# A kernel with a fixed order of work on one core: indirect transfers tied to attention's score tiles, experts' blocks at another spacing

## The chip, the cores and the metric

The kernel runs on one core of a Trainium2 chip. The time is the device time of one execution in microseconds, the median of several runs. Before the change it is 1869.07 us (three runs, 1868.53 to 1869.78). One execution was profiled; it took 1872.38 us, and its trace has a span of 1871.1 us.

## What is computed

Two layers act on 4096 tokens of 128 features (4 sequences of 1024). Layer 0 is a linear recurrence (RWKV-6) plus a mixture of experts. Layer 1, in which the change lies, adds two branches to its input: causal attention with 16 query heads of 8 features and one shared key and value head, and two rounds ("loops") of a mixture of 8 experts, each token going to the best two.

```python
att = einsum('bhtd,bsd->bhts', q, k) * scale       # 16 heads, T = 1024, causal
y = einsum('bhts,bsd->bthd', softmax(att), v)
for _ in range(2):                                 # experts
    z_norm = rmsnorm(z, norm_w)
    scores = softmax(z_norm @ router_w)            # top 2 of 8, weights renormalised
    z = z + sum_e cw[:, e] * (silu(z_norm @ w1[e]) * (z_norm @ w3[e])) @ w2[e]
```

## The kernel before

Layer 1 begins at about 829 us of the trace. Each engine runs a fixed list of instructions. The list is made by `merge`: several streams (attention's maxima, attention's sums, attention's output, routing, experts) each name a *place*, a number on a planned time line, for their next step, and the step with the lowest place comes next on that engine. Places set nothing but the order; what an instruction waits for at run time is semaphores.

Attention works in 16 tasks (a sequence and 4 heads). It has two passes. The first makes the scores and takes the maximum of each row (TensorE L1573, VectorE L1603 and L1607). The second makes the scores again with the maximum subtracted (L1676, and the mask L1680 on the diagonal), ScalarE takes the exponential (L1700), and TensorE multiplies by the values into `ax_sums` (L1657, four heads for every two tiles). A *wide tile* here is one use of the two double PSUM banks `wide0` and `wide1`: 24 for the maxima of a task ("max tile"), 24 for its sums ("sum tile"), and one turn of the maxima, 784 in all. `SPEED` says how many units of place a task takes; tasks of the first pass run two ahead of the second. When the four heads' sums are complete VectorE copies them out (L1712, `ax_y`), and the next task's first L1657 waits for that copy. The output of a quarter or half sequence follows (L1735, L1760, L1762, L1741, L1776, L1747, L1767).

The experts work in four phases: two loops, each over two halves ("groups") of the tokens. A phase has routing (VectorE, a chain of small steps, from `ROUTE`), a *scatter* of the 2 x 16 token tiles to the slots of their experts in HBM (32 indirect transfers on GpSimd, L2046, from `SCATTER`), 39 *blocks* of 128 slots (from `BLOCKS`, spaced by `STEP`), and a *gather* of the results to the tokens (32 indirect transfers, L2060, from `COMBINE`), added to `zt` by VectorE in four chunks of eight transfers (L2231, L2236). `GATHER` is the distance in place between two indirect transfers. A block takes the rows of its slots from HBM (SyncE, L2088), turns them on TensorE (L2146), multiplies by w1 (L2124) and w3 (L2135), passes through ScalarE (L2183, L2194) and VectorE (L2212, L2219), and multiplies by w2 (L2155); SyncE stores the result (L2097) and loads each block's weights (384 KB, L2077). The first row load of a phase waits for all 32 scatters of that phase, the first gather for all 39 stored results. SyncE's list is in order too.

At the end VectorE adds both branches (L2252) and SyncE writes the output (L2104).

## Time and profile before

| | |
|---|---|
| median of 3 runs | 1869.07 us (1868.53 to 1869.78) |
| profiled execution | 1872.38 us, span 1871.1 us |
| TensorE busy | 1541.5 us (82%) |
| VectorE busy | 1200.0 us (64%) |
| ScalarE busy | 905.7 us (48%) |
| GpSimd busy | 377.4 us (20%) |
| GpSimd's queue | 8192 packets, 16.79 MB, 3.3% of 16 engines |
| SyncE's queue | 130528 packets, 158.02 MB, 27.8% |

Busy time is the time in which an engine executes, as a share of the span. A busy TensorE is not one at its peak: the profile also gives the clock granted to it, of which it shows two levels, 2.4 GHz (shown as 1.00) and 1.2 GHz (0.50). An idle time is put down to what ended it; it matters only on the path that sets the end.

### The profile page before, as it was taken

The numbers are of one execution on the slowest core, as the hardware profiler recorded it, in microseconds if no ns is written. First come the engines' busy times: TensorE is split into PE (matmuls) and PEld (weight loads), VectorE is DVE, ScalarE is ACT, GpSimd is POOL, SyncE is SP. The second block draws the span as 40 slices with busy tenths as digits, with TensorE's granted clock in tenths as the row PEclk, the third lists the DMA queues.
The fourth block names the chain that finished last, engine by engine and source line by source line (L and its number), as shares of the span: only waits on it lengthen the run. The fifth ranks groups of instructions, "written<-read, shape, count | busy, mean of one in ns | idle before, by whom it ended". The sixth has DMA issues, their size and how long they took to land.

```text
span 1871.1 us, 29138 instructions
## 1 busy us (share of the span) xinstructions
PE 1541.5 (82%) x10580; PEld 728.8 (39%) x10580; DVE 1200.0 (64%) x3023; ACT 905.7 (48%) x1429; POOL 377.4 (20%) x349
## 2 busy tenths in 40 slices
PE   5679898988989897735688988898888898889994
PEld 2233233333423322312234444455454544444442
DVE  3675677669467733868765656776667666686523
ACT  1246566656656665411344544554454455435562
POOL 4002111112211111000550000605115060230005
PEclk8869998988889898865579989978999889999997
DMA  6112222212122221330223433534344244453332
GB/s 210 31 57 69 73 89 75 73 60 96 62 73 84 77 76 68 91 96 6 88 84 117 120 101 88 151 93 132 117 110 134 86 141 117 129 139 103 113 92 63
DMA packets 139006, 177.08 MB, mean 95 GB/s; under 512 B 18768, under 2 KB 93136, under 8 KB 138608
## 3 DMA queue, kind: packets, MB, share of 16 engines
q1 hardware_dynamic: 130528, 158.02, 27.8%
q0 software_dynamic: 8192, 16.79, 3.3%
q8 instruction: 85, 1.39, 0.3%
q14 instruction: 57, 0.47, 0.1%
q10 hardware_dynamic: 144, 0.40, 0.1%
HBM read 133.34 MB, written 41.81 MB: 94 GB/s over the span
## 4 chain that ended last, share of the span: by engine, by line
PE 37%; DVE 13%; issue 4%; ACT 3%; POOL 2%; DMA 2%; SPq 1%; ACTq 0%; DVEq 0%
PE ax_sums L1657 7%; PE sh_bank L2124 6%; PE wide L1573 5%; PE wide L1676 4%; PE sh_bank L2135 4%; PE sh_bank L2155 4%; DVE am_top L1607 4%; DVE wide L1603 3%; ACT ax_prob L1700 2%; PE wide L1680 2%; POOL x L2060 2%; PE sh_bank L1857 1%; PE sh_bank L2146 1%; DMA m_rows<-slot_tokens 1%; PE sh_bank L1735 1%
## 5 line engine op out<-in xcount | busy, mean ns | idle before, releaser
L1700 ACT ACTIVATE ax_prob<-wide 128x1024 f32<-128x1024 f32 (+3 forms) x384 | 309.8, 810 | 323.7 <-PE wide L1680 228.5
L509 ACT ACTIVATE m_act_h<-m_up,const 128x1024 f32<-128x1024 f32 x256 | 278.3, 1112 | 204.1 <-PE m_up L469 203.4
L1603 DVE CUSTOM_DVE_ANT_0 wide<-wide,const 128x384 f32<-128x384 f32 (+3 forms) x512 | 241.6, 514 | 109.8 <-PE wide L1573 108.1
L1607 DVE TENSOR_REDUCE am_top<-wide 128x2 f32<-128x1024 f32 x128 | 156.8, 1225 | 135.3 <-PE wide L1573 135.0
L2060 POOL DMA_INDIRECT x<-slot_results,mr_slots x128 | 123.4, 964 | 532.2 <-issue 270.8
L1573 PE MATMUL wide<-al_ks,al_qs 48*128 48x512 bf16 (+3 forms) x768 | 142.3, 369 | 100.5 <-DVE am_top L1607 40.6
L555 POOL TENSOR_TENSOR m_prod<-m_prod 128x512 f32<-128x512 f32 x64 | 89.2, 1396 | 516.3 <-DVE m_prod L525 516.3
L2046 POOL DMA_INDIRECT slot_tokens<-mr_zn,mr_slots x128 | 123.1, 962 | 343.7 <-DVE mr_slots L2002 305.9
L1657 PE MATMUL ax_sums<-ax_prob,al_vs 128*32 128x512 f32 (+3 forms) x1536 | 176.5, 534 | 0.0
L469 PE MATMUL m_up<-m_terms,w1s 96*128 96x512 bf16 x512 | 159.6, 410 | 12.8 <-ACT m_act_h L509 12.7
L486 PE MATMUL m_sums<-m_act_h,const 128*32 128x512 f32 x1024 | 147.0, 649 | 27.0 <-DVE m_prod L525 20.5
L525 DVE SCALAR_TENSOR_TENSOR m_prod<-m_sums,const,m_share 128x512 f32<-128x512 f32 x128 | 94.8, 742 | 96.8 <-PE m_sums L486 95.5
L1676 PE MATMUL wide<-al_qs,al_ks 51*128 51x512 bf16 (+3 forms) x768 | 136.0, 351 | 17.1 <-ACT ax_prob L1700 14.7
L2124 PE MATMUL sh_bank<-m_tok,m_wt 128*128 128x128 f32 x624 | 131.2, 319 | 17.4 <-issue 12.1
L2135 PE MATMUL sh_bank<-m_tok,m_wt 128*128 128x128 f32 x624 | 125.4, 309 | 7.9 <-DVE m_act L2212 7.8
L2124 PEld LDWEIGHTS sh_bank<-m_tok,m_wt 128*128 128x128 f32 x624 | 92.0, 201 | 74.9 <-issue 72.7
L1573 PEld LDWEIGHTS wide<-al_ks,al_qs 48*128 48x128 bf16 x768 | 37.6, 95 | 207.1 <-issue 58.6
L2135 PEld LDWEIGHTS sh_bank<-m_tok,m_wt 128*128 128x128 f32 x624 | 91.6, 200 | 49.3 <-issue 36.3
L2155 PE MATMUL sh_bank<-m_wt,m_hid 128*128 128x128 f32 x624 | 103.9, 292 | 0.7 <-DVE m_hid L2219 0.7
L2194 ACT ACTIVATE m_act<-sh_bank 128x256 f32<-128x256 f32 x156 | 59.6, 382 | 91.1 <-PE sh_bank L2124 90.8
L2212 DVE SCALAR_TENSOR_TENSOR m_act<-m_act,sh_bank 128x256 f32<-128x256 f32 x156 | 64.9, 416 | 57.9 <-ACT m_act L2194 57.7
L469 PEld LDWEIGHTS m_up<-m_terms,w1s 96*128 96x128 bf16 x512 | 37.7, 101 | 162.9 <-issue 97.1
(293 smaller groups left out, 2268.5 us busy)
## 6 DMA issues: line engine op xcount, KB each, us to landing
m_wt<-in_experts SPq DMA_DIRECT2D x156, 384.0 KB, 3.1
m_share<-shares SPq DMA_DIRECT2D x128, 256.0 KB
m_rows<-slot_tokens SPq DMA_DIRECT2D x156, 64.0 KB
slot_results<-m_y SPq DMA_DIRECT2D x156, 64.0 KB
stack<-mp_part SPq DMA_DIRECT2D x48, 128.0 KB
m_terms<-stack SPq DMA_DIRECT2D x64, 96.0 KB, 2.0
qstack<-ap_qpart SPq DMA_DIRECT2D x48, 128.0 KB, 2.3
al_qs<-qstack SPq DMA_DIRECT2D x32, 192.0 KB, 3.5
```

The lines of the kernel that those rows point to most:

```text
L469: p = E.matmul(self.up[u][:, j, :], self.w1s[:, (4 * half + ep) * P:(4 * half + ep + 1) * P], self.terms[:, q % slots, :], start=True, sto ...
L509: A.activation(self.act_h[:, slot, :, :], self.up[u][:, :, :], ACT.Gelu, bias=self.w("b1", 4 * half + ep, 4 * half + ep + 1)).then_inc(sel ...
L1573: p = E.matmul(wide.bank("max", i, m)[:, x, 0:n], *self.keys_queries(i, blk, a, x, seg, n), start=True, stop=True)
L1603: p = V.tensor_tensor_reduce(wide.bank("max", i, m)[:, x, 0:n], wide.bank("max", i, m)[:, x, 0:n], self.w("later_s", TILE - n, TILE), -1.0 ...
L1607: V.tensor_reduce(dst, wide.bank("max", i, m)[:, :, 0:n], AX, ALU.max, negate=True).then_inc(*wide.empties("max", i, m))
L1657: p = E.matmul(self.sums[VW * h:VW * h + VW, off:TILE], self.loads.vs[:, b % 2, blk, :], self.prob[:, g % 3, h, off:TILE], start=blk == 0, ...
L1676: p = E.matmul(wide.bank("sum", i, u)[:, x, off:TILE], self.loads.ks[rows, b % 2, blk * CH:(blk + 1) * CH], self.loads.qs[rows, i % self.l ...
L1700: A.activation(self.prob[:, g % 3, 2 * a:2 * a + 2, off:TILE], wide.bank("sum", i, u)[:, :, off:TILE], ACT.Exp, scale=SCALE).then_inc(*wid ...
L2060: G.indirect_dma_start(self.back[q % 2][:, n, m, :], None, self.results[ph], bass.IndirectOffsetOnAxis(ap=self.route.slots[g][n][:, c * NC ...
L2124: p = E.matmul(bank[:, f * BLOCK:(f + 1) * BLOCK], self.wt[n % 4][:, f * P:(f + 1) * P], self.tok[n % 2][:, :], start=True, stop=True)
L2135: p = E.matmul(bank[:, f * BLOCK:(f + 1) * BLOCK], self.wt[n % 4][:, MF + f * P:MF + (f + 1) * P], self.tok[n % 2][:, :], start=True, stop ...
L2155: p = E.matmul(shared.bank("y", ph, b)[:, 0:HID], self.hid[n % 2][:, f * BLOCK:(f + 1) * BLOCK], self.wt[n % 4][:, 2 * MF + f * HID:2 * MF ...
```

## The change

The five constants of the plan become others, and each indirect transfer gets one more wait: it may start only when as many wide tiles have been filled by TensorE as have a place in front of its own. The spacing of indirect transfers goes from 1.25 to 2.0 units of place, that of blocks from 4.78 to 4.4, the first block from place 84 to 108, the second routing from 45 to 68, and a task of attention beside blocks takes 55.5 units instead of 53. What is computed stays the same.

```diff
--- before.py
+++ after.py
@@ -1193,6 +1193,10 @@
     def empties(self, *key):
         return self.taken[self.number[key] % len(self.banks)], 1
 
+    def in_front(self, place):
+
+        return sum(at < place for at in self.place.values())
+
     def within(self, *key):
 
         following = self.order[self.number[key] + 1] if self.number[key] + 1 < len(self.order) else None
@@ -1367,12 +1371,12 @@
 BLOCK = 128
 NBLK = 2 * GT * CH // BLOCK + ME - 1
 PHASES = [(loop, g) for loop in range(2) for g in range(GROUPS)]
-GATHER = 1.25
-STEP = 4.78
+GATHER = 2.0
+STEP = 4.4
 MOVED = GATHER * 2 * GT
-BLOCKS = [84.0 + (STEP * NBLK + 3.0) * ph for ph in range(len(PHASES))]
+BLOCKS = [108.0 + (STEP * NBLK + 3.0) * ph for ph in range(len(PHASES))]
 COMBINE = [start + STEP * NBLK + 4.5 for start in BLOCKS]
-ROUTE = [0.0, 45.0] + [COMBINE[ph] + MOVED + 4.0 for ph in range(len(PHASES) - GROUPS)]
+ROUTE = [0.0, 68.0] + [COMBINE[ph] + MOVED + 4.0 for ph in range(len(PHASES) - GROUPS)]
 SCATTER = [start + 38.0 for start in ROUTE]
 COMBINED = [c + MOVED + 3.0 for c in COMBINE]
 
@@ -1384,7 +1388,7 @@
 
 
 
-SPEED = [(0.0, 26.0), (52.0, 40.0), (BLOCKS[0], 53.0), (BLOCKS[-1] + STEP * NBLK, 34.0)]
+SPEED = [(0.0, 26.0), (52.0, 40.0), (BLOCKS[0], 55.5), (BLOCKS[-1] + STEP * NBLK, 34.0)]
 
 LEAD = 2
 
@@ -2034,26 +2038,30 @@
 
 
 
-    def gpsimd_scatter(self):
+    def gpsimd_scatter(self, wide):
         G, g_ = self.k.nc.gpsimd, self.k.pool
         for ph, (loop, g) in enumerate(PHASES):
             for i in range(GT):
                 for n in range(2):
-                    yield SCATTER[ph] + GATHER * (2 * i + n)
+                    here = SCATTER[ph] + GATHER * (2 * i + n)
+                    yield here
+                    g_.wait_ge(wide.filled, wide.in_front(here))
                     g_.wait_ge(self.blanked, 16 * GROUPS)
                     g_.wait_ge(self.route.step, ROUTE_STEPS * (ph + 1))
                     g_.wait_ge(self.route.zn_made, GC * (ph + 1))
                     G.indirect_dma_start(self.tokens[g], bass.IndirectOffsetOnAxis(ap=self.route.slots[g][n][:, i:i + 1], axis=0),
                                          self.route.zn[g][:, i, :], None).then_inc(self.scattered[ph], 16)
 
-    def gpsimd_gather(self):
+    def gpsimd_gather(self, wide):
         G, g_ = self.k.nc.gpsimd, self.k.pool
         for ph, (loop, g) in enumerate(PHASES):
             for c in range(GC):
                 q = GC * ph + c
                 for n in range(2):
                     for m in range(NC):
-                        yield COMBINE[ph] + GATHER * (2 * NC * c + NC * n + m)
+                        here = COMBINE[ph] + GATHER * (2 * NC * c + NC * n + m)
+                        yield here
+                        g_.wait_ge(wide.filled, wide.in_front(here))
                         for x in range(2):
                             g_.wait_ge(self.y_stored[x], 16 * ((NBLK * (ph + 1) + 1 - x) // 2))
                         g_.wait_ge(self.combined, q - 1)
@@ -2391,7 +2399,7 @@
             merge(prep.gpsimd(), moe0.gpsimd(), ordered=True)
             k.meet(q, 2)
             k.meet(q, 3)
-            merge(experts.gpsimd_scatter(), experts.gpsimd_gather(), ordered=True)
+            merge(experts.gpsimd_scatter(wide), experts.gpsimd_gather(wide), ordered=True)
 
         sync_program()
         tensor_program()
```

The places are compared with one another only, so the order of the work shows what moved. TensorE, at the first block of the first phase. Before, its first L2146 stands behind 87 wide tiles (67 max, 18 sum, 2 turns):

```order
L1676 MATMUL wide<-al_qs,al_ks 128x512 x2
L1680 MATMUL wide<-bf_earlier_t,bf_ident 128x128 x2
L1657 MATMUL ax_sums<-ax_prob,al_vs 32x512 x4
L1573 MATMUL wide<-al_ks,al_qs 128x512 x2
L2146 MATMUL sh_bank<-shared,m_rows 128x128
L1676 MATMUL wide<-al_qs,al_ks 128x384 x2
L1680 MATMUL wide<-bf_earlier_t,bf_ident 128x128 x2
L1573 MATMUL wide<-al_ks,al_qs 128x384 x2
L2124 MATMUL sh_bank<-m_tok,m_wt 128x128 x2
L1676 MATMUL wide<-al_qs,al_ks 128x384 x2
L1680 MATMUL wide<-bf_earlier_t,bf_ident 128x128 x2
L1657 MATMUL ax_sums<-ax_prob,al_vs 32x512 x4
L2135 MATMUL sh_bank<-m_tok,m_wt 128x128 x2
```

After (L2154 is the former L2146, L2132 the former L2124, L1577 and L1680 the max and the sum tile), it stands behind 117 (81 max, 33 sum, 3 turns):

```order
L1661 MATMUL ax_sums<-ax_prob,al_vs 32x256 x4
L1577 MATMUL wide<-al_ks,al_qs 128x512 x2
L1680 MATMUL wide<-al_qs,al_ks 128x512 x2
L2154 MATMUL sh_bank<-shared,m_rows 128x128
L1577 MATMUL wide<-al_ks,al_qs 128x128 x2
L1680 MATMUL wide<-al_qs,al_ks 128x512 x2
L2132 MATMUL sh_bank<-m_tok,m_wt 128x128
L1661 MATMUL ax_sums<-ax_prob,al_vs 32x128 x4
L2132 MATMUL sh_bank<-m_tok,m_wt 128x128
L1577 MATMUL wide<-al_ks,al_qs 128x512 x2
L2143 MATMUL sh_bank<-m_tok,m_wt 128x128 x2
```

The first block moved behind 14 max tiles, 15 sum tiles and a turn. Between the first block and the last the count goes from 317 max, 343 sum and 14 turns to 302, 302 and 12.

TensorE again, at the last block's last matmul (L2155 before, L2163 after). Before, 23 wide tiles follow it, all of the sums:

```order
L1657 MATMUL ax_sums<-ax_prob,al_vs 32x256 x4
L1676 MATMUL wide<-al_qs,al_ks 128x512 x2
L1680 MATMUL wide<-bf_earlier_t,bf_ident 128x128 x2
L2155 MATMUL sh_bank<-m_wt,m_hid 128x128 x2
L1676 MATMUL wide<-al_qs,al_ks 128x512 x2
L1680 MATMUL wide<-bf_earlier_t,bf_ident 128x128 x2
L1657 MATMUL ax_sums<-ax_prob,al_vs 32x128 x4
```

After, 51 follow, 49 of them sum tiles (the other two are a max tile and a turn):

```order
L1577 MATMUL wide<-al_ks,al_qs 128x512 x2
L1680 MATMUL wide<-al_qs,al_ks 128x128 x2
L1684 MATMUL wide<-bf_earlier_t,bf_ident 128x128 x2
L2163 MATMUL sh_bank<-m_wt,m_hid 128x128 x2
L1577 MATMUL wide<-al_ks,al_qs 128x512 x2
L1680 MATMUL wide<-al_qs,al_ks 128x128 x2
L1684 MATMUL wide<-bf_earlier_t,bf_ident 128x128 x2
L1661 MATMUL ax_sums<-ax_prob,al_vs 32x256 x4
L1680 MATMUL wide<-al_qs,al_ks 128x512 x2
L1684 MATMUL wide<-bf_earlier_t,bf_ident 128x128 x2
L1680 MATMUL wide<-al_qs,al_ks 128x512 x2
```

So 26 more sum tiles, a max tile and a turn stand behind the blocks: task 14's sums are now there as well as task 15's. The first gather of the last phase has its place three tiles behind this point, the last gather three tiles in front of the end of the list; its wait asks for 781 filled tiles of 784.

VectorE, at the end: the copies of the sums (L1712 before, L1716 after) and the chunks of the last gather (L2231 and L2236 before, L2239 and L2244 after). Before:

```order
L1712 COPY ax_y<-ax_sums 128x512 x2
L2231 SCALAR_TENSOR_TENSOR zt<-x,mr_share,zt 128x128 x4
L2236 SCALAR_TENSOR_TENSOR zt<-x,mr_share,zt 128x128 x4
L1760 RECIPROCAL ao_inverse<-sh_bank 128x16
L1762 TENSOR_TENSOR ao_scaled<-sh_bank,ao_inverse 128x128
L2252 TENSOR_TENSOR zt<-zt,xt 128x512
```

After:

```order
L1716 COPY ax_y<-ax_sums 128x512
L2239 SCALAR_TENSOR_TENSOR zt<-x,mr_share,zt 128x128 x4
L2244 SCALAR_TENSOR_TENSOR zt<-x,mr_share,zt 128x128 x4
L2260 TENSOR_TENSOR zt<-zt,xt 128x512
L2239 SCALAR_TENSOR_TENSOR zt<-x,mr_share,zt 128x128 x4
L2244 SCALAR_TENSOR_TENSOR zt<-x,mr_share,zt 128x128 x4
L1716 COPY ax_y<-ax_sums 128x512
L2260 TENSOR_TENSOR zt<-zt,xt 128x512
L1716 COPY ax_y<-ax_sums 128x512
```

The copy of task 14's second half (the second L1716 shown) moved from in front of the first chunk of the gather to behind its second chunk.

## Rows read from the trace of the kernel before

**Rows 1.** Busy time by stage of layer 1: start and two parts of it, phases, end.

```profile
core 0: us, PE busy (x) PEld busy (x) DVE busy (x) ACT busy (x) POOL busy (x), PEclk, DMA share, GB/s
829.00:951.00 122.00, 75.25 (x359) 30.38 (x359) 98.27 (x333) 29.71 (x43) 34.24 (x36) 0.53 0.14 42
910.00:920.00 10.00, 9.09 (x67) 6.35 (x64) 3.76 (x15) 2.54 (x5) 7.56 (x9) 0.78 0.33 94
930.00:950.00 20.00, 16.58 (x74) 3.42 (x70) 12.93 (x41) 8.19 (x8) 2.62 (x3) 0.50 0.13 46
951.00:1615.00 664.00, 584.39 (x4141) 324.01 (x4139) 435.29 (x1311) 315.90 (x639) 150.46 (x157) 0.93 0.40 116
1615.00:1814.00 199.00, 176.03 (x1314) 98.63 (x1314) 118.10 (x337) 100.83 (x205) 30.87 (x32) 0.98 0.42 120
1841.00:1871.10 30.10, 7.13 (x28) 5.74 (x28) 12.00 (x37) 0.60 (x1) 14.38 (x15) 0.55 0.22 61
```

**Rows 2.** Timeline of TensorE before the first block: start, duration, line.

```profile
932.29 1.94 PE L1657 MATMUL ax_sums<-ax_prob,al_vs 128*32 128x512 f32 x8
...
937.98 1.93 PE L1657 MATMUL ax_sums<-ax_prob,al_vs 128*32 128x512 f32 x8
...
942.60 1.93 PE L1657 MATMUL ax_sums<-ax_prob,al_vs 128*32 128x512 f32 x8
```

**Rows 3.** Waits from 829 to 951: total us, times, longest.

```profile
PE wide L1573 <- DVE am_top L1607: 17.0, 17, 1.4
```

**Rows 4.** Timeline of TensorE from the last block to its last sum tile.

```profile
1814.08 0.39 PE L1676 MATMUL wide<-al_qs,al_ks 51*128 51x512 bf16 x2
...
1814.52 0.66 PE L2155 MATMUL sh_bank<-m_wt,m_hid 128*128 128x128 f32 x4
...
1825.43 0.66 PE L1735 MATMUL sh_bank<-shared,ax_y 128*128 128x128 f32 x4
...
1833.27 0.66 PE L1735 MATMUL sh_bank<-shared,ax_y 128*128 128x128 f32 x4 [0.97 <-DVE ao_scaled L1762]
...
1838.06 1.16 PE L1747 MATMUL sh_bank<-const,ao_turned 128*128 128x128 f32 x8
...
1839.90 1.06 PE L1657 MATMUL ax_sums<-ax_prob,al_vs 128*32 128x256 f32 x16
```

**Rows 5.** Timeline of TensorE, a max tile at full clock and what follows.

```profile
1168.51 0.39 PE L1573 MATMUL wide<-al_ks,al_qs 48*128 48x512 bf16 x2
1168.83 0.33 PE L2146 MATMUL sh_bank<-shared,m_rows 128*128 128x128 f32 x1
```

**Rows 6.** Chain of waits at the end: start, duration, piece.

```profile
1813.09 1.53 DMA slot_results<-m_y
...
1819.23 0.94 POOL x L2060
...
1857.45 0.94 POOL x L2060
1858.70 2.49 DMA x<-slot_results,mr_slots
```

**Rows 7.** Timeline of VectorE at the end.

```profile
1840.64 1.14 DVE L2231 SCALAR_TENSOR_TENSOR zt<-x,mr_share,zt 128x128 f32<-128x128 f32 x4 [5.36 <-DMA x<-slot_results,mr_slots]
...
1844.07 0.68 DVE L1712 COPY ax_y<-ax_sums 128x512 f32<-128x512 f32 x1
...
1863.60 0.29 DVE L1762 TENSOR_TENSOR ao_scaled<-sh_bank,ao_inverse 128x128 f32<-128x128 f32 x1
```

**Rows 8.** Timeline of TensorE around a late row load, and the chain there.

```profile
1102.88 0.33 PE L2146 MATMUL sh_bank<-shared,m_rows 128*128 128x128 f32 x1 [1.44 <-DMA m_rows<-slot_tokens]
...
1112.03 0.61 PE L1573 MATMUL wide<-al_ks,al_qs 48*128 48x512 bf16 x2
...
1098.52 4.31 DMA m_rows<-slot_tokens
```

**Rows 9.** Waits of TensorE for row loads, 951 to 1165.

```profile
PE sh_bank L2146 <- DMA m_rows<-slot_tokens: 3.4, 3, 1.8
```

## Prediction

> **What bounds the kernel now.** I read the windows by stage first, then the waits and the timeline of TensorE in each stage, then the chain at the end. The windows of layer 1 [rows 1] show three kinds of stretch. From 829 to 951 us there are no blocks: TensorE is busy 75 of 122 us at a granted clock of 0.53, VectorE 98 of 122. In the four phases, 951 to 1615 and 1615 to 1814, TensorE is busy 584.4 + 176.0 = 760.4 of 863 us at 0.93 and 0.98 and the others are not near their limit: TensorE bounds. Then come 27 us of sum tiles alone, and 30.1 us in which TensorE is busy 7.1: the chain there [rows 6] runs through GpSimd, whose 32 gathers start at 1819.23 and follow one another every 1.27 us up to the last at 1858.70 ((1858.70 - 1819.23) / 31), while the attention's last sum tile ended at 1840.96 [rows 4]. So the end is set by gathers that begin only after the last block, and each tile of attention that stands behind the last block fills a time that is now empty.
>
> The change leaves the work the same and moves it: 14 max, 15 sum tiles and a turn out of the phases to in front of the first block, 26 sum tiles, one max tile and a turn behind the last one. The phases lose 15 max, 41 sum tiles and 2 turns. What counts is what a tile costs in each place.
>
> **Price of a tile.** A sum tile without blocks beside it: task 15's sums run from 1814.08 to 1840.96 [rows 4], 26.9 us. In it lie one L2155 (0.6), the output of a half sequence (four L1735 of 0.6, one L1741, not shown, of as much, L1747 of 1.1, together 4.1) and 0.97 us idle before the fourth L1735. 26.9 - 0.6 - 4.1 - 1.0 = 21.2 us for 24 tiles, 0.88 each. A max tile of 512 columns at full clock: 1168.83 - 1168.51 = 0.32 [rows 5]; over the widths of a task (352 columns on average) I estimate 0.27. In front of the first block, where the clock is at its lower level: from the L1657 at 932.29 to that at 942.60 are eight tiles, half max and half sum, in 10.3 us [rows 2], 1.29 each with routing's two small products of about 1.1 us among them; the second half alone, 937.98 to 942.60, gives 1.15. I take 1.15.
>
> **1. Start, +32.** 29 tiles x 1.15 = 33.4, and 0.3 for the turn. Against it: the second routing moves from behind 43 tiles to behind 70. Its VectorE steps left the stretch in which VectorE was full (98 of 122 us busy, and 17.0 us of TensorE waiting for L1607 alone [rows 1, 3]) for one in which it has slack, worth about 2. So +32. Ends: +37 (1.3 each), +17 (the tiles' price at full clock, (0.88 + 0.27) / 2 = 0.58).
>
> **2. Phases, -44.** 41 x 0.88 + 15 x 0.27 + 2 x 0.3 = 40.7 us of tiles leave them. Only 760.4 of 863 us there are busy; if the idle time and the loss by clock go with the work, the saving is 40.7 x 863 / 760.4 = 46.2. I take 44, ends -40 and -47. The blocks' own chain (L2146, L2183, L2124, L2194, L2212, L2135, L2219, L2155) gets no shorter; blocks stood nearly as densely in the last phase already (39 in 199 us with 148 tiles between them, now about 154), so I see no new bound from it.
>
> **3. Scatter beside its phase, +2.5.** In the third and fourth phase the last scatter is now held until 422 (576) tiles are filled, and the first L2146 stands behind 426 (580). In the first two there are eight tiles and a hundred between. A transfer by GpSimd lands 2.49 us after its start [rows 6], the row load takes 1.5 (like the result store in rows 6) to 4.3 us [rows 8]: 4.0 to 6.8 us, against four tiles and parts of a block, some 3.5 to 4.5 us. So TensorE waits 0 to 3 us, twice; SyncE is held too, with the next weights and row loads behind it, but these are a block or more ahead. Taken +2.5, ends 0 and +6.
>
> **4. Row loads, 0.** In the first phase TensorE waited 3 times, 3.4 us, for row loads [rows 9], while the second scatter ran at full rate beside them. Spread over twice the time, these should go: -3. But a row load has its turn on SyncE right behind the store of the block three before it, 6.05 units of place ahead of its L2146 (7.25 less 1.2) where it was 6.81. A unit has lasted 863 / 754.7 = 1.14 us and would last 819 / 695.4 = 1.18, so its lead goes from 7.8 to 7.1 us, less what ScalarE and SyncE lag; and a late one took 4.31 [rows 8]. I charge +3 for that. Ends -4 and +15 (rival B). The Trainium skill, page "DMA: Bandwidth & Descriptors", section "SWDGE vs HWDGE vs iDMA", says that GpSimd's and SyncE's transfers use different queues inside each DMA engine, which it serves in turn. By that the spread helps each row and weight load in all the six other scatters and gathers as well; but TensorE's idle time in the phases is mostly not for rows (3.4 us in the first, of 79.6 idle in the first three together), so it would add nothing to the sum.
>
> **5. Tiles behind the last block, +23.5.** 26 x 0.88 + 0.3 + 0.3. Ends 21 and 26.
>
> **6. The copy behind the gather's chunks, +1.** Let T be the last block's L2155 (1814.52 before [rows 4]). The first gather still starts at T + 4.7 [rows 6], the 16th at T + 4.7 + 15 x 1.27 = T + 23.8 (the places of the new waits are passed earlier), it lands at T + 26.3, its chunk takes 2.2 us of VectorE (L2231 1.14 [rows 7] and as much for L2236), the copy 0.7: T + 29.2. Task 15's first L1657 waits for this copy; TensorE reaches it after 31 tiles, T + 0.6 + 26.5 = T + 27.1. It waits 2.1 us, where 0.97 us of waiting goes [rows 4]. +1, ends 0 and +6.
>
> **7. The end, -19.** Now 1871.1 - 1840.96 = 30.1 us lie behind the last L1657. After, the last gather has its turn at 781 filled tiles, some 4 us ahead of the last L1657, lands 2.5 us later and is added before the sums are complete: the end hangs on attention's output. Copy 0.7 (instead of at 1844.07 [rows 7]), four L1735 2.4 and the last L1760 and L1762 0.6, then what now follows the last L1762, 1871.1 - 1863.89 = 7.2 [rows 7]: 10.9, with small waits 11. -19, ends -16 and -20.
>
> **Sum.** 32 - 44 + 2.5 + 0 + 23.5 + 1 - 19 = -4 us. On the profiled execution (span 1871.1, time 1872.4) that is 1868.4; the median of the runs lies 3.3 us below the profiled execution, so 1869.07 - 4 = **1865 us**. About 0.2% (3.7 us) is what a measurement of this kernel can tell from no change.
>
> **Rivals.** A: the start runs at full clock. Tiles stand densely for 65 tiles in a row, and now routing's products stand nearer the first block. For it: from 910 to 920 TensorE was busy 9.1 of 10 us and had the full clock for a part of it (0.78 on average). Against it: from 930 to 950, at the same mix, it was busy 16.6 of 20 us and stayed at the lower level all the time [rows 1]. Then a tile costs some 0.8 instead of 1.15, also a few of those that stood there before: -10 to -14, 1853. The Trainium skill, page "TensorE: Matmul & The Clock Gate", section "What's actually happening", says the throttled clock is the default and activity releases it; the mean of 0.53 in the stretch agrees, but whether this mix is activity enough only the run shows. Nothing of the sum rests on that.
>
> B: slower. Row loads come late in the phases. Place: L2146. Price: in rows 8 TensorE was idle 1.44 us for one and then worked at the lower clock (an L1573 at 1112.03 takes 0.61 where 0.39 is its time at full clock [rows 5]), about 10 us, which costs 5: 6.5 us each. It decides from where the load's 4.3 us exceed its lead, 7.1 us less the lags, that is when SyncE and ScalarE are 2.8 us late. Two to three more such events in four phases: +13 to +19 on the sum, 1881. For it: three waits in the first phase, at a lead that was longer. Against: the middle of the phases has few of them, and the last phase, as dense as all will be, ran at a clock of 0.98.
>
> C: the spread gives more than I count. The chunks of the gather and routing fell together on VectorE; drawn apart they leave fewer waits in the phases. It has no row of its own to price it by; if the granted clock of the first 664 us of the phases (0.93) came a quarter of the way to the last phase's 0.98 [rows 1], that would be 664 x 0.0125 / 0.93 = 9 us: 1856.
>
> D: the work is moved and nothing won: the start costs 1.3 a tile and the copy's wait 6: +4 + 5, 1874.
>
> **Chances.** The sum 0.46 (its own range 1858 to 1872), A 0.13, C 0.09, B 0.18, D 0.14. Of the sum's 0.46, 0.23 is below 1865.3, 0.21 within 0.2%, 0.02 above. D gives 0.03 to no change and 0.11 to slower. Faster by over 0.2%: 0.23 + 0.22 = 0.45; within: 0.24; slower: 0.02 + 0.18 + 0.11 = 0.31. The range reaches into A, C and B: 1851 to 1880.
>
> **What would show it.** Step 1: the first L2146 at about 983 instead of 950, and the granted clock between 951 and 983. Step 2: the last L2155 about 9 us earlier, near 1805. Step 3: a wait of L2146 for `m_rows` at the first block of the third and fourth phase. Step 4: its waits elsewhere, and lower clock behind them. Step 6: a wait of L1657 for `ax_y` some 29 us behind the last L2155. Step 7: 11 us between the last L1657 and the end, with gathers ended before it. I am wrong if the phases shorten by less than 35 us or more than 55, or if the end of the chain is still GpSimd's.

## Result: 1.9% slower, where 0.2% faster was forecast

The changed kernel takes 1906.94 us (median of 10 runs, 1900.18 to 1919.44), the kernel before 1874.1 beside it (10 runs, 1864.77 to 1888.08): ratio 1.0187, 95% interval 1.015 to 1.0223. Forecast was 1865, 1851 to 1880. The profiled execution took 1917.72 us, with a span of 1916.4 and a mean granted clock of 0.855 (before 0.881). In what follows, one run each of e12 and e13 that took over 1.5% more than the fastest run of its kernel is left out of the ratios and means.

The windows of the changed kernel, cut where its stages now end, answer to [rows 1]. Columns are stretch, length, busy time of TensorE, its weight loads, VectorE, ScalarE and GpSimd, each with its instructions, granted clock, DMA share, GB/s.

```profile
835.90:986.60 150.70, 98.71 (x500) 35.56 (x500) 115.73 (x387) 38.87 (x57) 31.01 (x33) 0.53 0.11 31
986.60:1638.40 651.80, 567.95 (x3856) 319.97 (x3854) 402.36 (x1203) 298.23 (x610) 152.50 (x160) 0.90 0.41 118
1638.40:1844.00 205.60, 185.14 (x1274) 104.56 (x1272) 129.80 (x380) 92.72 (x195) 30.38 (x32) 0.91 0.41 118
1844.00:1903.40 59.40, 52.90 (x403) 16.04 (x403) 17.57 (x53) 37.50 (x51) 30.21 (x32) 0.83 0.18 47
1903.40:1916.40 13.00, 5.91 (x28) 4.92 (x28) 5.93 (x19) 0.60 (x1) 0.00 (x0) 0.64 0.14 42
```

The start and the end did what was forecast. The phases did not: their clock is 0.90 and 0.91 where it was 0.93 and 0.98 [rows 1], and the tiles behind the last block have 0.83. I cut both traces at the first L2146 (L2154 now), the last product of a block and the last L1657 (L1661 now), and added up the time at the lower clock and TensorE's idle time in each stage:

```
                      before                    after           difference
                  us   low clock  idle     us   low clock  idle      us
layer 0        828.9     200      155    835.9     222      154      +7.0
start          121.4     115       47    150.7     140       52     +29.3
phases         864.9     102      103    857.4     162      104      -7.5
tiles behind    25.8       0        2     59.4      20        7     +33.6
end             30.1      27       23     13.0       9        7     -17.1
span          1871.1                    1916.4                      +45.3
```

The code of layer 0 is the same in both; its length differed between 826 and 841 us over the nineteen kernels that were profiled, so 7 of the 45 us belong to the execution and not to the change.

TensorE's waits in the phases of the changed kernel (engine, line, what ended the wait: total us, times, longest), to be set beside the same list of the kernel before:

```profile
PE sh_bank L2154 <- DVE m_act L2220: 17.8, 20, 2.2
PE wide L1577 <- DVE am_top L1611: 16.5, 30, 1.6
PE sh_bank L2132 <- issue: 10.7, 21, 1.4
...
PE sh_bank L2143 <- DVE m_act L2220: 8.2, 9, 2.1
```

and of the kernel before:

```profile
PE wide L1573 <- DVE am_top L1607: 23.5, 42, 1.1
...
PE sh_bank L2124 <- issue: 12.1, 21, 1.3
...
PE sh_bank L2135 <- DVE m_act L2212: 7.8, 7, 2.4
PE sh_bank L2146 <- DVE m_act L2212: 4.7, 8, 0.9
PE sh_bank L2146 <- DMA m_rows<-slot_tokens: 4.4, 5, 1.8
```

The idle time as a whole is the same, 103 and 104 us, but it lies elsewhere. The turn of the next block's rows (L2146, now L2154) takes the PSUM bank that the first product of the block before filled, and this bank comes free when VectorE has read it (L2212, now L2220). Of this wait there were 4.7 us in eight pieces, and there are 17.8 us in twenty, up to 2.2 long. One of them, first TensorE, then VectorE (start, duration, engine, line; in brackets the idle time ahead and what ended it), then the windows of the time before, behind and after that:

```profile
1286.44 0.28 PE L1684 MATMUL wide<-bf_earlier_t,bf_ident 128*128 128x128 bf16 x2
1288.53 0.30 PE L2154 MATMUL sh_bank<-shared,m_rows 128*128 128x128 f32 x1 [1.80 <-DVE m_act L2220]
...
1290.39 0.63 PE L2132 MATMUL sh_bank<-m_tok,m_wt 128*128 128x128 f32 x2
```

```profile
1286.02 0.25 DVE L1887 RECIPROCAL mr_rstd<-mr_rstd 128x16 f32<-128x16 f32 x1 [1.21 <-ACT mr_rstd L1828]
1286.83 1.23 DVE L1611 TENSOR_REDUCE am_top<-wide 128x2 f32<-128x1024 f32 x1 [0.56 <-PE wide L1684]
1287.97 0.41 DVE L2220 SCALAR_TENSOR_TENSOR m_act<-m_act,sh_bank 128x256 f32<-128x256 f32 x1
```

```profile
1279.00:1289.00 10.00, 6.89 (x51) 3.79 (x49) 8.24 (x19) 7.12 (x14) 0.00 (x0) 1.00 0.22 61
1289.00:1295.50 6.50, 6.16 (x32) 4.26 (x30) 5.74 (x21) 1.95 (x5) 0.00 (x0) 0.51 0.24 71
1295.50:1306.00 10.50, 9.41 (x83) 7.46 (x82) 2.89 (x15) 4.89 (x11) 0.00 (x0) 0.98 0.34 101
```

L2220 stands in VectorE's list behind the 1.23 us reduce of a max tile. It ends at 1288.38, TensorE goes on at 1288.53, and from 1289 to 1295.5 the granted clock is at its lower level, though TensorE is then busy 6.16 of 6.5 us. In the clock record of the phases there are 22 such falls; at eleven the longest gap just before is one in front of L2154 (ten of these gaps end with L2220). In the kernel before it is two of 15, and both of these wait for a row load, none for L2212. That a gap precedes a fall does not prove that it made it: behind the last block TensorE has the same two gaps, 0.55 and 0.75 us, in the changed kernel and in e2 (the same constants), and 17 us at the lower clock followed in the one and none in the other. What a wait costs is therefore taken from the experiments that remove it.

### The profile page after: what moved, and what is told of

Read it like the earlier page. It is cut to its first block, busy times and chain, and to the rows that moved or that the text cites. A ratio compares the mean times of both kernels' runs of the same rounds, so it can differ in the third digit from the quotient of the medians.

```text
span 1916.4 us, 29153 instructions
## 1 busy us (share of the span) xinstructions
PE 1592.5 (83%) x10580; PEld 745.5 (39%) x10580; DVE 1202.2 (63%) x3023; ACT 907.7 (47%) x1429; POOL 374.9 (20%) x349
## 4 chain that ended last, share of the span: by engine, by line
PE 39%; DVE 14%; issue 3%; ACT 3%; DMA 1%; SPq 1%; POOL 0%; ACTq 0%; DVEq 0%; POOLq 0%
PE ax_sums L1661 8%; PE sh_bank L2132 6%; PE wide L1577 5%; PE wide L1680 4%; PE sh_bank L2163 4%; PE sh_bank L2143 4%; DVE wide L1607 4%; DVE am_top L1611 3%; ACT ax_prob L1704 2%; PE wide L1684 2%; PE sh_bank L2154 1%; PE sh_bank L1861 1%; PE sh_bank L1739 1%; DVE m_act L2220 1%; DVE zt L2239 1%
## 5 line engine op out<-in xcount | busy, mean ns | idle before, releaser
L1611 DVE TENSOR_REDUCE am_top<-wide 128x2 f32<-128x1024 f32 x128 | 156.8, 1225 | 158.9 <-PE wide L1577 158.3
L1577 PE MATMUL wide<-al_ks,al_qs 48*128 48x512 bf16 (+3 forms) x768 | 145.5, 378 | 85.0 <-DVE am_top L1611 34.2
L1661 PE MATMUL ax_sums<-ax_prob,al_vs 128*32 128x512 f32 (+3 forms) x1536 | 193.3, 580 | 1.5 <-DVE ax_y L1716 1.5
L1680 PE MATMUL wide<-al_qs,al_ks 51*128 51x512 bf16 (+3 forms) x768 | 141.8, 368 | 24.0 <-ACT ax_prob L1704 18.6
L2132 PE MATMUL sh_bank<-m_tok,m_wt 128*128 128x128 f32 x624 | 136.6, 329 | 20.5 <-issue 10.7
L2143 PE MATMUL sh_bank<-m_tok,m_wt 128*128 128x128 f32 x624 | 130.0, 317 | 13.5 <-DVE m_act L2220 8.2
L2132 PEld LDWEIGHTS sh_bank<-m_tok,m_wt 128*128 128x128 f32 x624 | 95.7, 208 | 82.8 <-issue 80.8
L2143 PEld LDWEIGHTS sh_bank<-m_tok,m_wt 128*128 128x128 f32 x624 | 95.1, 207 | 57.6 <-issue 37.7
L1577 PEld LDWEIGHTS wide<-al_ks,al_qs 48*128 48x128 bf16 x768 | 37.8, 95 | 189.4 <-issue 62.1
L2163 PE MATMUL sh_bank<-m_wt,m_hid 128*128 128x128 f32 x624 | 109.1, 302 | 2.3 <-DVE xt L1771 1.6
L2163 PEld LDWEIGHTS sh_bank<-m_wt,m_hid 128*128 128x128 f32 x624 | 92.2, 212 | 11.1 <-issue 7.1
```

What stands on the lines that cost most here:

```text
L1577: p = E.matmul(wide.bank("max", i, m)[:, x, 0:n], *self.keys_queries(i, blk, a, x, seg, n), start=True, stop=True)
L1611: V.tensor_reduce(dst, wide.bank("max", i, m)[:, :, 0:n], AX, ALU.max, negate=True).then_inc(*wide.empties("max", i, m))
L1661: p = E.matmul(self.sums[VW * h:VW * h + VW, off:TILE], self.loads.vs[:, b % 2, blk, :], self.prob[:, g % 3, h, off:TILE], start=blk == 0, ...
L1680: p = E.matmul(wide.bank("sum", i, u)[:, x, off:TILE], self.loads.ks[rows, b % 2, blk * CH:(blk + 1) * CH], self.loads.qs[rows, i % self.l ...
L2132: p = E.matmul(bank[:, f * BLOCK:(f + 1) * BLOCK], self.wt[n % 4][:, f * P:(f + 1) * P], self.tok[n % 2][:, :], start=True, stop=True)
L2143: p = E.matmul(bank[:, f * BLOCK:(f + 1) * BLOCK], self.wt[n % 4][:, MF + f * P:MF + (f + 1) * P], self.tok[n % 2][:, :], start=True, stop ...
```

## Accounting by clock over all runs

Each run has its mean granted clock. From it follows the time at the lower level, 2 x (1 - clock) x time, and, if all work and all waits at the lower level went at double speed, what would be left at the full one, clock x time. These are the means of each kernel's runs (each ratio compares with runs of the kernel before on the same chip, and the ratios are what to compare; the first row is the mean of one such group):

```
kernel                    ratio (95% interval)     mean us  clock   low us  us x clock
before (23 runs)          1                        1872.4   0.8807   447     1649
changed                   1.0187 (1.015-1.0223)    1909.9   0.8592   538     1641
e1  waits alone           1.0038 (1.0012-1.0065)   1878.5   0.8787   456     1651
e2  changed, no waits     1.0148 (1.0115-1.018)    1895.1   0.8658   509     1641
e3  STEP 4.4              0.9999 (0.9978-1.002)    1869.4   0.8854   428     1655
e4  changed, turn -0.8    1.0355 (1.0326-1.0385)   1934.9   0.8555   559     1655
e5  late start            1.0043 (1.0023-1.0064)   1884.3   0.8774   462     1653
e6  STEP 4.4, late start  1.0204 (1.0168-1.024)    1913.2   0.8603   534     1646
e7  e6, tasks at 55.5     1.0142 (1.0115-1.017)    1901.8   0.8635   519     1642
e8  locked, 84.0          1.0024 (1.0001-1.0047)   1877.4   0.8924   404     1675
e9  locked, 86.1          1.0009 (0.9987-1.0032)   1875.1   0.8782   457     1647
e10 locked, 109.5         1.0093 (1.0056-1.013)    1892.6   0.8645   513     1636
e11 e3, chunks later      0.9921 (0.9896-0.9946)   1858.5   0.8902   408     1654
e12 changed, L2220 early  1.0037 (1.0008-1.0065)   1877.8   0.8713   484     1636
e13 changed, turn -1.0    1.0242 (1.0191-1.0294)   1910.6   0.8658   513     1654
e14 locked, 107.5         1.0351 (1.0314-1.0387)   1937.9   0.8732   492     1692
e15 e11, L2212 early      0.9898 (0.987-0.9925)    1850.7   0.8910   403     1649
e16 before, L2212 early   0.9939 (0.9916-0.9962)   1862.7   0.8829   436     1645
e17 e6, L2212 early       0.9952 (0.993-0.9975)    1865.3   0.8785   453     1639
```

By this account the changed kernel has 8 us less of work and waits and 91 us more at the lower clock, which count as 45 us. The 8 us are no confirmation of the forecast of -4: that one had the start's 29 tiles at the price of the lower clock. In the profiles the start has 25 us more at the lower level, as forecast, and the phases have 60 more, which was not.

## Experiments: the parts of the change

**e1**, the kernel before with the two new waits and none of the five constants:

```
+                    g_.wait_ge(wide.filled, wide.in_front(here))
```

> The new waits alone, under the plan of the kernel before (all five constants as before). Theory S (the spacing of the blocks costs the time): ratio to before 0.997 to 1.004, since every wait's count is reached before or within a tile of the time at which the transfer started anyway. Theory W (transfers that are held make VectorE's or SyncE's work late): 1.01 to 1.02, with waits of VectorE for the gather inside the phases.

1876.48 us, 0.4% slower. The waits of TensorE in the phases are those of before (wide L1577 for L1611 23.3, L2154 for m_act 3.9). The waits cost little, as theory S said; theory W is refuted.

**e2**, the changed kernel without these waits.

> The changed kernel without the new waits: all the constants, the transfers free to run back to back. Theory S: as slow as the changed kernel, 1.015 to 1.022. Theory W: back to 1.000 or below, near my forecast of 0.998.

1.0148: the constants hold about 1.5 of the 1.9%, and the two parts add up (1.0148 + 0.0038). Theory W had 1.000 or below.

**e3**, the kernel before with one constant.

```
-STEP = 4.78
+STEP = 4.4
```

> The kernel before with blocks spaced by 4.4 instead of 4.78 and nothing else: first block still behind 87 tiles, 52 tiles behind the last. Theory S: the phases from first to last block take 845 us or more where pure tile prices give about 820 (864 less 20 max and 27 sum tiles at 1.13), and the end comes later, 1.005 to 1.015. Rival P (the start costs it, not the spacing): 0.985 to 0.995, since the start is untouched and the end's idle 19 us are won.

0.9999, between the two theories: neither had no change at all. In the profile the phases are 26 us shorter (838.9 us against 864.9) and the end 20, but 65.0 us stand behind the last block (25.8 before), three waits for the copy of the sums among them.

**e4**, the changed kernel with the turn of rows nearer to its block.

```
-            uses["t", ph, b], ... = at - 1.2, ...
+            uses["t", ph, b], ... = at - 0.8, ...
```

> The changed kernel with each block's turn of its rows 0.4 place units later (at -0.8 instead of -1.2), so that no turn stands only two wide tiles behind the first product of the block before it (40 do in the changed kernel, 6 in the one before). If the turn's wait for its PSUM bank is what opens the gaps: TensorE's waits of L2154 for VectorE's L2220 fall from 17.8 us to under 6, less time at the lower clock in the phases, and 10 to 20 us less than the changed kernel, ratio to before 1.008 to 1.014. If those waits only take the place of others: as the changed kernel, 1.015 to 1.022, perhaps with new waits of L2132 for ScalarE's copy.

1.0355, above both ranges. The wait meant is smaller, and another takes its place:

```profile
PE sh_bank L2132 <- issue: 23.1, 36, 1.4
...
PE sh_bank L2132 <- ACT m_tok L2191: 10.5, 19, 1.1
...
PE sh_bank L2154 <- DVE m_act L2220: 5.7, 12, 0.8
```

The block's first product (L2132) now waits more: for the copy of the turned rows (L2191) 10.5 us where it was 2.3, and 23.1 us, where it was 10.7, for which the profile names no cause. At eight of 25 falls of the clock the longest gap in the 5 us before is one in front of L2132. A turn that moves later gives its wait to a neighbour.

**e5**, the kernel before with late start alone, and **e6**, with late start and STEP 4.4.

```
-BLOCKS = [84.0 + ...
-ROUTE = [0.0, 45.0] + ...
+BLOCKS = [108.0 + ...
+ROUTE = [0.0, 68.0] + ...
```

> The kernel before with only the start moved: first block at place 108 and second routing at 68 (first block behind 117 tiles instead of 87, 8 tiles behind the last). Prices of the prediction: start +29, phases -(14 max, 15 sum, 1 turn) and what leaves the tail +14 or so, which is hidden behind the same end: 1.005 to 1.010. If the moved start is what upsets the phases (theory M: how routing, gather and attention's tasks meet in the phases): phases no shorter for 30 fewer tiles in the first three, 1.012 or more. Theory S (spacing) has nothing to add here: 1.005 to 1.010.

> The kernel before with blocks at 4.4 and the start moved (108, 68), transfers at 1.25 and tasks at 53 as before. The spacing alone gave 0.9999 to the start's cost. If the changes add up: about 1.003 to 1.010. If they multiply (M): 1.012 to 1.018, as the changed kernel without its waits, 1.015.

1.0043 and 1.0204, the first just below what was expected, the second above it. Late start costs 0.4%, denser blocks nothing, both together 2%: they do not add up. In e6 TensorE waited 30.0 us for m_act at L2146, 40 times, and of 28 falls 14 stand behind it; in e3 there were two, in e5 none.

**e7**, e6 with attention's tasks at 55.5 units instead of 53, as the changed kernel has them.

> As the changed kernel without the new waits and with the transfers at 1.25 instead of 2.0 (tasks at 55.5, blocks at 4.4, start moved). TensorE's order in front of the chip differs from the changed kernel's only where routing and scores' turns stand. If the wider spread of gather and scatter (theory W's other half: VectorE's chunks and routing later) makes the loss: clearly below 1.015, near e6. If the density of tasks (55.5: four tiles a block instead of 4.2, so that 40 turns of rows stand two tiles behind the last block's product) makes it: 1.013 to 1.017.

1.0142, as e2 within the intervals. That leaves for `GATHER` 2.0, the only thing in which e2 differs from e7, nothing that these intervals (0.3% either way) can tell. The slower tasks do not make the loss, as the expectation had it: e6, without them, is the slower one.

## Experiments: does it matter behind which tile a block stands?

A task has 24 pairs of a max and a sum tile in 53 units, 2.21 a pair. STEP 4.4 is nearly two pairs, so the blocks of a phase stand at nearly the same place between the tiles; 4.78 drifts through all. In e6 two phases, whose blocks stand behind the masked kind of max tile, took 232 and 244 us, the others 208 and 186. I made the lock exact.

**e8** and **e9**, every block two pairs behind the last, with two offsets:

```
-STEP = 4.78
-BLOCKS = [84.0 + (STEP * NBLK + 3.0) * ph for ph in ...]
+STEP = 53 / 12
+BLOCKS = [84.0 + (STEP * NBLK + STEP) * ph for ph in ...]     e8; 86.1 in e9
```

> The kernel before with two numbers changed: STEP = 53/12 = 4.417, and the same in place of the 3.0 between phases. A task of attention takes 53 units of place in the phases and has 24 pairs of a max and a sum tile, so that a block now takes exactly two pairs, and a phase eighty. All 156 blocks have their first product 0.4 to 0.8 units behind a max tile of the kind that is masked (two L1603 on VectorE), and the next max tile is the kind with the 1.2 us reduce (L1607). Theory L (lock: what counts is behind which max tile the blocks stand; the phases of the STEP 4.4 and late-start kernels that stood behind the masked kind took 232 to 244 us, the others 186 to 208): all four phases slow, 228 to 240 each, together about 930 against 865 before; the end is some 20 shorter and tiles behind the last block cost 45: 1945 us, ratio 1.03 to 1.05. Theory N (only how dense the blocks are counts): as the kernel with STEP 4.4, 1.000, within 0.003.

> The same with the first block at 86.1 instead of 84.0, one pair of tiles later: nothing else is changed. Two thirds of the blocks have their first product 0.8 to 1.2 units behind a max tile with the reduce, a third behind a masked one followed by another masked one (tasks' first half). Theory L: the phases take 190 to 210 each, together about 810; with 45 of sum tiles behind the last block, a copy behind the gather's chunks (9 us and the lower clock behind it, as with STEP 4.4) and 10 at the end: 1850 us, ratio 0.985 to 0.995. Theory N: the same time as the kernel with offset 84.0, within 0.3%.

1.0024 and 1.0009: theory L is refuted, its 1.03 to 1.05 was far off, and the two times are equal as theory N had them. But the two equal times are made of different things. The phases, e8 first:

(Below, as for the changed kernel: stretch, busy times, clock, then the longest waits of TensorE.)

```profile
951.00:1812.20 861.20, 709.28 (x5297) 399.15 (x5299) 549.34 (x1640) 387.95 (x821) 181.04 (x189) 0.96 0.41 117
```

```profile
PE wide L1573 <- DVE am_top L1607: 73.2, 97, 1.1
PE wide L1573 <- DVE am_top L1603: 19.1, 37, 1.1
...
PE sh_bank L2146 <- DVE m_act L2212: 3.2, 4, 1.2
```

and e9:

```profile
951.40:1814.00 862.60, 776.17 (x5291) 438.04 (x5287) 555.20 (x1636) 390.31 (x820) 180.05 (x189) 0.91 0.40 117
```

```profile
PE sh_bank L2146 <- DVE m_act L2212: 28.5, 44, 1.8
PE sh_bank L2135 <- DVE m_act L2212: 15.2, 10, 2.6
PE sh_bank L1735 <- DVE m_act L2212: 12.0, 10, 1.9
```

In e8 TensorE is idle 152 us of the phases, most of it in short waits ahead of a wide tile, and 76 us at the lower clock. In e9 it is idle 86 us, most of it in waits for m_act, and 154 at the lower clock. The offset alone, one pair of tiles, takes the turn's waits from 3.2 to 28.5 us. Over all timed runs e8 has 28 us more of work and waits at equal clock (1675 against 1647) and 53 less at the lower level, 26 in time: the same. A microsecond of waiting cost more in e9 than in e8. The Trainium skill, page "TensorE: Matmul & The Clock Gate", section "What's actually happening", says that activity releases the throttle. By the busy share of the whole stretch it would be e9 that has the higher clock, and the traces show the opposite. Single gaps fit the falls better, but not all: at ten of e9's 19 a gap of 0.77 to 1.81 us in front of L2146 stands just before, the longest fall (30.7 us from 1490.9) has no gap over 0.2 us in the 7 us before it, and most of the 44 waits of the turn for m_act had no fall behind them.

**e10**, e9's spacing and kind of place with late start (first block at 109.5, routing at 68), and **e14**, the same with 107.5, so that the blocks stand as in e8.

> The same spacing with the first block at 109.5 and the second routing at 68 (late start), an offset chosen so that the blocks of all four phases have the place behind the same kinds of max tile that they have with offset 86.1. Theory L: the late start costs what it costs at STEP 4.78, 0.4%, since what made late start and STEP 4.4 cost 2% together was that three of four phases fell behind the masked kind: ratio to the kernel before 0.99 to 1.00, at most 0.6% above that with offset 86.1. Theory M (late start and dense blocks cost more together than apart, whatever the offset): 1.5 to 2% above the kernel with offset 86.1.

> Late start and a block every two pairs as in the kernel with offset 109.5 (1.0093), at offset 107.5: all blocks stand 0.4 to 0.8 units behind a masked max tile, as in the kernel with offset 84.0 (1.0024), in whose phases no fall of the clock stood behind a wait of the turn of rows. Theory T: no such waits here either, low clock in the phases below 100 us against 179, ratio 1.003 to 1.007. Theory M (late start costs through the start alone and dense blocks add to it whatever stands behind what): 1.009 or more.

1.0093 and 1.0351. e10 is 0.8% above e9, between the two theories. e14 contradicts theory T, which had 1.003 to 1.007 and less than 100 us at the lower clock in the phases: its turn of rows waits hardly (3.0 us), and yet it is, with e4, the slowest of all. Its phases are 898.8 us long, 119 of them at the lower clock, and TensorE idles 159 us in them. In its whole list of waits the largest is

```profile
PE wide L1573 <- DVE am_top L1607: 72.9, 86, 1.9
```

no more than e8's 73.2 but with pieces up to 1.9 us where the longest was 1.1. At eight of its 17 falls the longest gap in the 5 us before is one in front of L1573. So a plan without the wait of the turn can be slow too, and gaps in front of wide tiles can precede falls as well. e8 and e14, with blocks in the same bin of places, differ by 38 us in the phases; 43 us more at the lower clock count for 21 of them. Why they differ stays open.

## Experiments: taking the wait away

**e12**, the changed kernel with L2220 earlier in VectorE's list. By the two traces 51 of 156 change places in VectorE's list.

```
-                yield shared.place["a", ph, b] + 1.6
+                yield shared.place["a", ph, b] + 1.1
```

> The changed kernel with L2220 (it empties the bank that the next block's turn of rows, L2154, takes) at 1.1 instead of 1.6 units of place behind the block's first product on VectorE; 47 of 156 now stand ahead of a max tile's work there. Theory T (the clock falls behind the waits of L2154 for m_act: 11 of the 22 falls in the phases, and late start and dense blocks together make these waits): the waits fall from 17.8 to below 6 us, the low clock in the phases from 150 to about 115 us, the time by 15 to 20 us: ratio to the kernel before 1.008 to 1.011. Theory D (any gap costs the same wherever it stands): 12 us less waiting there come back at the wide tiles, the time stays at 1.019 within 0.3%. A third outcome: VectorE now waits for ScalarE's tanh in front of the max tile, 1.02 or more.

1.0037, from 1.0187: the line is worth 1.5%. This is not four fifths of the change's loss, since the same line makes the kernel before faster too (e16 below, 0.9939). Both with the early L2220 or L2212, the changed kernel is 1.0% slower than the kernel before (1.0037 against 0.9939); without it 1.9%. So the line accounts for about half of the loss. Its waits in the phases, beginning with the longest, and that of the turn:

```profile
PE wide L1577 <- DVE am_top L1611: 18.5, 35, 1.6
PE sh_bank L2132 <- issue: 13.4, 23, 1.4
...
PE sh_bank L2154 <- DVE m_act L2220: 2.0, 4, 0.7
```

17.8 us have become 2.0 and idle time in the phases is 89 us instead of 104. The whole kernel has, in the mean of the runs, 484 us at the lower clock instead of 538. No profile shows in which stage these went: the profiled execution of e12 took 1897.81 us, the longest of its twelve, and its phases had no better clock than those of the changed kernel:

```profile
982.30:1824.50 842.20, 752.94 (x5128) 425.61 (x5126) 531.00 (x1581) 390.25 (x804) 183.10 (x192) 0.90 0.42 120
```

Theory D is refuted. The gain is larger than theory T's 15 to 20 us: by the means 32, of which 27 by the clock and 5 at equal clock.

**e13**, the changed kernel with the turn of rows at -1.0.

> The changed kernel with the turn of rows 1.0 instead of 1.2 units of place ahead of its block's first product, so that 132 of 152 blocks (before: as good as all) have three wide tiles between their first product and the next turn, where the change left 40 with two. Theory T: waits of L2154 for m_act below 6 us as in the kernel before (4.7), ratio 1.008 to 1.012, if the first product L2132 does not wait for the copy of the turned rows as it did with 0.8 (10.5 us, and 23 us of issue, ratio 1.0355). If the gap between turn and first product is what costs at 0.8, half of that wait is here: 1.02 to 1.03.

1.0242, no better than the changed kernel, as the second expectation had it. The wait was nearly halved and the neighbour's grew, as in e4:

```profile
PE sh_bank L2132 <- issue: 16.6, 26, 1.4
...
PE sh_bank L2154 <- DVE m_act L2220: 10.1, 14, 1.8
...
PE sh_bank L2132 <- ACT m_tok L2191: 6.6, 12, 1.1
```

**e16**, the kernel before with the line of e12, and **e17**, e6 with it (by the traces 40 and 97 of 156 change places).

> The kernel before with L2212 at 1.1 instead of 1.6 units behind the first product; 45 of 156 change places with parts of a max tile. Its turn of rows waited 4.7 us for m_act. Theory T: little to win, 0.995 to 1.000. Theory E (the earlier place is worth the same in every kernel, 1.5%): 0.985.

> The kernel with STEP 4.4 and late start (1.0204), in which the turn of rows waited 30.0 us for m_act, 40 times, and 14 of 28 falls of the clock stood behind it, with L2212 at 1.1 instead of 1.6; 97 of 156 change places. Theory T: these waits go to below 10 us and the time to 1.003 to 1.010. If another wait takes their place (L2124 or L2135): 1.015 or more.

0.9939 and 0.9952. e16 gains 0.6%, somewhat more than theory T had and far from theory E. e17 gains 2.5%, from 1.0204, and is even better than expected. Phases of e6 and of e17, and in them the waits at the turn:

```profile
980.40:1850.00 869.60, 769.20 (x5235) 428.77 (x5233) 539.34 (x1593) 403.43 (x818) 179.85 (x189) 0.91 0.40 116
PE sh_bank L2146 <- DVE m_act L2212: 30.0, 40, 1.4
```

```profile
989.20:1814.00 824.80, 742.07 (x5235) 416.55 (x5233) 536.80 (x1593) 400.01 (x818) 179.78 (x189) 0.94 0.41 122
PE sh_bank L2146 <- DVE m_act L2212: 1.0, 3, 0.6
```

The phases shrank from 869.6 to 824.8 us, with 98 us at the lower clock instead of 156. With the early L2212, late start and STEP 4.4 together cost 0.1% (0.9952 against 0.9939), where they cost 2% without it. This is the test of the joint cost: it hangs on the place of L2212 in VectorE's list. The wait of the turn went with it; smaller waits for L2212 moved too, so the share of the turn's alone is not separated.

What this line does not explain is the 0.8% between e12 (1.0037) and e17 (0.9952), both with it. They differ by the new waits (0.4% in e1), the tasks at 55.5 and `GATHER` 2.0; the last two were not tried with the early L2212, and what they cost there stays open.

## Experiments: the tiles behind the last block

In e3 the gain of the phases was lost behind them, where L1657 waited for the copy of the sums (L1712), which stood behind chunks that waited for gathers; the largest of three:

```profile
1805.41 1.94 PE L1657 MATMUL ax_sums<-ax_prob,al_vs 128*32 128x512 f32 x8 [4.07 <-DVE ax_y L1712]
```

The L1657 itself then takes 1.94 us, as at the lower clock in [rows 2]. **e11** is e3 with the last phase's chunks later in VectorE's list:

```
-                yield COMBINE[ph] + GATHER * 2 * NC * (c + 1) + 2.5
+                yield COMBINE[ph] + GATHER * 2 * NC * (c + 1) + (9.0 if ph == len(PHASES) - 1 else 2.5)
```

(and 10.5 instead of 4.0 for the last half in `total_at`).

> The kernel with STEP 4.4 alone, and the last phase's chunks of the combine moved from 2.5 to 9.0 units of place behind their gathers on VectorE, so that the copies of the sums (L1712) stand ahead of the chunks that still wait for a gather. If the three waits of TensorE for that copy (4.07, 3.59 and 1.50 us) and the lower clock behind them go, the tiles behind the last block take 50 instead of 65 us: -10 to -15, ratio 0.992 to 0.996. If the chunks then come late at the end, the last L2252 hangs on them: the end grows from 9.7 to 15 or more and half of it is given back: 0.996 to 1.000. If the copy was not the cause: 1.000.

0.9921, at the lower edge of what was expected. The waits there, 9.2 us in three, are one:

```profile
PE ax_sums L1657 <- DVE ax_y L1712: 3.5, 1, 3.5
```

The tiles behind the last block take 57.6 us where they took 65.0, and the end stays at 9.7. **e15** is e11 with L2212 early; only 11 of 156 change places.

> The kernel with STEP 4.4 and the later chunks at its end (0.9921), and L2212 at 1.1 instead of 1.6 units behind the first product; only 11 of 156 change places. Theory T: its turn of rows hardly waits, so nothing is won: 0.990 to 0.993.

0.9898 (0.987 to 0.9925), 1851.45 us against 1873.09: the best of all, 22 us below the kernel before. Its interval overlaps that of e11, so the last step is not proved.

## Why the prediction was wrong, step by step

**1, start, +32:** 150.7 against 121.4 is +29.3. Right, in size and mechanism. Its clock stayed at 0.53, so rival A fell.

**2, phases, -44:** wrong, the failed step. They shortened by 7.5 us. I had said that idle time and the loss by clock would go with the work. With half of the low clock taken off, the phases went from 814 to 776 us: -38, near the 40.7 us of tiles. But idle time did not go with the tiles (103 and 104), and the time at the lower clock rose from 102 to 162 us: +30. The sentence that failed is "The blocks' own chain [...] gets no shorter; [...] so I see no new bound from it". With the new spacing and start, the turn of rows came up to VectorE's L2220 in its place behind a max tile, 17.8 us of waiting where it was 4.7. I read the last phase as proof that such density is harmless: its stretch took 199 us at 0.98 [rows 1]. e3, with all phases as dense, agrees with that; what I could not see there is that a shift of the start puts the same spacing against other tiles (e6). That the place of L2220 is behind it is shown for late start and STEP 4.4 together (e6, e17), and for about half of the loss of the changed kernel (e12 against e16). The cause of the rest stays open but for the 0.4% of the new waits, and so does why the clock fell oftener.

**3, scatter beside its phase, +2.5, and 4, row loads, 0:** TensorE waited at most 0.2 us for m_rows at the first block of the third or fourth phase, where 0 to 3 us each were forecast. In all phases its waits for row loads went from 4.4 us in five to 2.2 in two: step 4 had both signs in it, and the one for which rows spoke came true. e1 bounds the price of the waits at 0.1 to 0.65%. Rival B named the right consequence, a gap and the lower clock behind it, and its 1881 was the nearest of the forecasts; but this was luck, since its cause, late row loads, became rarer. It was the bank, not the transfer.

**5, tiles behind the last block, +23.5, and 6, the copy, +1:** 59.4 against 25.8 is +33.6. The number of tiles was right, their price at full clock too; 20 us of the stretch were at the lower clock, which are the 10 missing. In e2, which has the same tiles there, the stretch had the full clock and took 51.1 us, +25.3. The copy's wait came as forecast, 1.49 us, and the tile behind it is one of those at less than full clock:

```profile
1879.35 1.70 PE L1661 MATMUL ax_sums<-ax_prob,al_vs 128*32 128x512 f32 x8 [1.49 <-DVE ax_y L1716]
```

**7, the end, -19:** 13.0 against 30.1 is -17.1. The last gather begins at 1899.58, and the end hangs on attention's output, as forecast:

```profile
1899.58 0.94 POOL L2068 DMA_INDIRECT x<-slot_results,mr_slots  x1 [1.07 <-PE wide L1684]
```

```profile
1905.15 0.69 DVE L1716 COPY ax_y<-ax_sums 128x512 f32<-128x512 f32 x1
...
1912.56 0.69 DVE L1771 TENSOR_TENSOR xt<-sh_bank,xt 128x512 f32<-128x512 f32 x1 [3.33 <-PE sh_bank L1751]
```

The 2 us more are two chunks on VectorE (from 1903.06) in front of this copy.

Of the 49 us between forecast (-4) and profile (+45.3), the phases hold 34, the tiles behind them 9, layer 0 of that execution 7, the end 2; the start gives 3 back.

## What to carry to other kernels

When the spacing of interleaved work on a fixed schedule shrinks, follow the smallest ring of buffers (here three PSUM banks) through its slowest reader, and look at what stands ahead of that reader in its engine's list: counting the work that moves is not enough. Sum idle time by who waits, and lay it beside the clock: in e9 86 us of idle time, most of it in waits for one VectorE instruction, went with as long a time as e8's 152 us in front of wide tiles. And test parts together as well as alone; two edits that cost 0.4% and nothing cost 2% together, and one line that moved an instruction of 0.41 us took this away. Try such a line on the kernel before too: it gained 0.6% there, and without this its worth to the changed kernel reads as four fifths of the loss instead of half.

## What was not expected of the hardware

Layer 0, the same instructions in all kernels, took 826 to 841 us. Within a kernel, runs differ by 0.4 to 1.3% and their time follows their clock: e12's runs go from 1863.23 us at 0.883 to 1888.16 at 0.864. A stretch with more waiting can have the higher clock (e8 0.96 with 152 us idle, e9 0.91 with 86), and one gap of 1.80 us was followed by 6.5 us at half clock in which TensorE was busy 95% of the time.
